# Local output projection as three f32r products of high and low parts

### Which function is being tuned?

```python
def local_attn(x, Wqkv, Wout):
    b, n, _ = x.shape
    nw = n // W
    qkv = x @ Wqkv.T
    q, k, v = jnp.split(qkv, 3, axis=-1)
    ...
    sim = jnp.einsum('bhnid,bhnjd->bhnij', q, ke) * SCALE
    ...
    attn = jax.nn.softmax(sim, axis=-1)
    o = jnp.einsum('bhnij,bhnjd->bhnid', attn, ve)
    o = o.transpose(0, 2, 3, 1, 4).reshape(b, n, H * DH)
    return o @ Wout.T
```

### What was edited?

`OT` becomes two tiles of f32r: `OThi`, the copy of the bank by ScalarE, and `OTlo`, the bank less `OThi`, by VectorE. `WoT` is split in the same way once: the high part by ScalarE behind the first 12 projection groups of batch row 0, the low part by GpSimd behind that. TensorE makes three products where it made one (high by high, high by low, low by high) and waits for the low values where it waited for the copy; ahead of the first batch row's scores it waits for the low weights. VectorE makes the low values at the start of the next tile's turn; those of a batch row's last tile stand ahead of the last low part (`li.low(dve, b + 1, 3)`) of the next row's tiles. Four small tiles are allocated earlier.

```diff
-        OT = s.sb("OT", [P, HP * P])
+        OThi, OTlo = s.sb("OThi", [P, HP * P], F32R), s.sb("OTlo", [P, HP * P], F32R)
+        Wohi, Wolo = s.sb("Wohi", [P, HP, C], F32R), s.sb("Wolo", [P, HP, C], F32R)
...
         def gpsimd(pool):
...
+            pool.wait_ge(wohi_made, 1)
+            pool.tensor_tensor(flat(Wolo[:]), flat(WoT[:]), flat(Wohi[:]).bitcast(F32), ALU.subtract).then_inc(wolo_made, 1)
...
         def scalar(act):
...
+                    if first and n == GH - 1:
+                        act.wait_ge(w_loaded, 16)
+                        act.activation(flat(Wohi[:]), flat(WoT[:]), ACT.Copy).then_inc(wohi_made, 1)
...
-                        act.activation(OT[:], bank_v[:], ACT.Copy).then_inc(oT_made, 1)
+                        act.activation(OThi[:], bank_v[:], ACT.Copy).then_inc(oT_made, 1)
...
         def vector(dve):
...
+            def low_values(i):
+
+                dve.wait_ge(oT_made, i + 1)
+                dve.tensor_tensor(OTlo[:], bank_v[:], OThi[:].bitcast(F32), ALU.subtract).then_inc(oTlo_made, 1)
...
                 for t in range(TB + 3):
                     v = t - 3
+                    if 0 <= v < TB - 1 or last and v == TB - 1:
+                        low_values(b * TB + v)
...
                         li.low(dve, b + 1, 2)
+                        low_values(b * TB + TB - 1)
                         li.low(dve, b + 1, 3)
...
         def tensor(pe):
...
                 if first:
-                    pe.wait_ge(w_loaded, 16)
+                    pe.wait_ge(wolo_made, 1)
                     pe.wait_ge(ln_made, 1)
...
-                        pe.wait_ge(oT_made, i + 1)
+                        pe.wait_ge(oTlo_made, i + 1)
...
-                        for p in range(HP):
-                            ins = pe.matmul(bank_o[:, 0:C], OT[:, P * p:P * (p + 1)], WoT[:, p], start=(p == 0), stop=(p == HP - 1))
+                        products = [(o, w, p) for o, w in ((OThi, Wohi), (OThi, Wolo), (OTlo, Wohi)) for p in range(HP)]
+                        for n, (o, w, p) in enumerate(products):
+                            ins = pe.matmul(bank_o[:, 0:C], o[:, P * p:P * (p + 1)], w[:, p], start=(n == 0), stop=(n == len(products) - 1))
```

More of the change, by code:

```diff
@@ L725, in windowed_attention @@
         WoT = s.sb("WoT", [P, HP, C])
-        OT = s.sb("OT", [P, HP * P])
+        k["gam"], k["nk"], k["NK"], k["NV"] = s.sb("gam", [P, CC]), s.sb("nk", [P, HP]), s.sb("NK", [P, HP * H]), s.sb("NV", [H, IN])
+        OThi, OTlo = s.sb("OThi", [P, HP * P], F32R), s.sb("OTlo", [P, HP * P], F32R)
+        Wohi, Wolo = s.sb("Wohi", [P, HP, C], F32R), s.sb("Wolo", [P, HP, C], F32R)
         outb = s.sb("outb", [P, 2, C])
@@ L758, in windowed_attention @@
         pT, pTe = s.sb("wpT", [P, H, P]), s.sb("wpTe", [P, HP, P])
-        k["gam"], k["nk"], k["NK"], k["NV"] = s.sb("gam", [P, CC]), s.sb("nk", [P, HP]), s.sb("NK", [P, HP * H]), s.sb("NV", [H, IN])
         bank_v, bank_o = ps[6], ps[7]
@@ L770, in windowed_attention @@
         pv_done, oT_made = s.sem("w_pv"), s.sem("w_oT")
+        oTlo_made, wohi_made, wolo_made = s.sem("w_oTlo"), s.sem("wohi_made"), s.sem("wolo_made")
         projected, z_made, out_made = s.sem("w_projected"), s.sem("z_made"), s.sem("out_made")
```

### What did one profiled run look like?

How to read it: one execution, slowest core, us unless ns; L and a number is a source line. 1 busy time by engine, 2 the same in 40 slices (tenths; PEclk the granted TensorE clock), 3 DMA queues, 4 the chain that set the end, 5 groups by cost and what they waited for, 6 DMA issues and landing times.

```text
span 898.1 us, 20074 instructions
## 1 busy us (share of the span) xinstructions
PE 828.4 (92%) x7374; PEld 721.1 (80%) x7374; DVE 516.2 (57%) x1501; ACT 517.9 (58%) x2088; POOL 254.6 (28%) x217
## 2 busy tenths in 40 slices
PE   7999988998999699898899988999899898998995
PEld 6789978997999699777788777887788777886774
DVE  1567876676776566843445344454676654544553
ACT  2677757866885688365664457545565345633331
POOL 1143313322231344103340123401243015654000
PEclk8999999999999899998999999999999999999997
DMA  9611100010010010200011000100011003220000
GB/s 263 222 42 36 36 14 20 28 36 12 24 35 35 1 37 24 72 1 1 26 33 40 1 1 31 38 30 1 2 38 48 13 2 124 72 66 24 7 7 12
DMA packets 31686, 34.92 MB, mean 39 GB/s; under 512 B 4144, under 2 KB 29808, under 8 KB 31600
## 3 DMA queue, kind: packets, MB, share of 16 engines
q1 hardware_dynamic: 29920, 30.80, 10.5%
q0 software_dynamic: 960, 2.62, 0.9%
q10 hardware_dynamic: 720, 0.39, 0.2%
HBM read 16.50 MB, written 13.11 MB: 33 GB/s over the span
## 4 chain that ended last, share of the span: by engine, by line
PE 77%; DVE 13%; ACT 5%; issue 3%; DMA 1%; DVEq 0%; POOL 0%; SPq 0%
PE psum L1263 14%; PE psum L685 13%; PE psum L649 8%; PE psum L1371 6%; PE psum L1294 4%; PE psum L1393 4%; PE psum L1401 3%; PE psum L630 3%; PE psum L1350 3%; ACT cross_probs L402 2%; PE psum L581 2%; PE psum L1301 2%; PE psum L665 2%; PE psum L1646 2%; PE psum L597 2%
## 5 line engine op out<-in xcount | busy, mean ns | idle before, releaser
L402 ACT ACTIVATE cross_probs<-psum,cross_mx 128x77 f32<-128x77 f32 x512 | 159.3, 363 | 59.9 <-DVE cross_mx L490 59.7
L849 POOL TENSOR_TENSOR window_E<-window_E,window_wrc 128x768 f32<-128x768 f32 x64 | 92.6, 1466 | 254.1 <-DVE window_wrc L1179 247.3
L322 POOL TENSOR_TENSOR cross_probs<-cross_probs,cross_rc 128x1232 f32<-128x1232 f32 x32 | 72.4, 2261 | 224.6 <-DVE cross_rc L556 224.6
L402 ACT ACTIVATION_READ_ACCUMULATOR cross_probs<-psum,cross_mx 128x1 f32 x512 | 124.5, 245 | 0.0
L896 ACT ACTIVATE window_E<-psum,window_wmx 128x192 f32<-128x192 f32 x256 | 103.8, 441 | 30.0 <-DVE window_wmx L1129 30.0
L685 PE MATMUL psum<-cross_Uhi,cross_pThi 128*128 128x256 f32 x320 | 93.2, 291 | 5.4 <-DVE cross_pTlo L498 5.4
L685 PE MATMUL psum<-cross_Uhi,cross_pTlo 128*128 128x256 f32 x320 | 90.5, 283 | 0.0
L685 PE MATMUL psum<-cross_Ulo,cross_pThi 128*128 128x256 f32 x320 | 90.5, 283 | 0.0
L685 PEld LDWEIGHTS psum<-cross_Uhi,cross_pThi 128*128 128x128 f32 x320 | 61.1, 191 | 7.2 <-issue 4.9
L920 ACT ACTIVATE window_wpT<-psum 128x512 f32<-128x512 f32 x64 | 34.8, 594 | 55.2 <-PE psum L1350 55.1
L1129 DVE TENSOR_REDUCE window_wmx<-psum 128x4 f32<-128x768 f32 x64 | 58.2, 951 | 13.5 <-PE psum L1301 12.9
(11 more groups left out here) (248 smaller groups left out, 1959.1 us busy)
## 6 DMA issues: line engine op xcount, KB each, us to landing
all_XR<-x SPq DMA_DIRECT2D x4, 1024.0 KB, 13.2
x_rows<-cross_x1b SPq DMA_DIRECT2D x32, 128.0 KB, 1.7
all_XR<-cross_x1b SPq DMA_DIRECT2D x32, 128.0 KB, 2.0
z_rows<-all_XR SPq DMA_DIRECT2D x32, 128.0 KB, 1.7
out<-window_outb SPq DMA_DIRECT2D x32, 128.0 KB, 1.7
window_Wst<-WqkvT SPq DMA_DIRECT2D x1, 1536.0 KB, 6.3
cross_WqT<-xWqT SPq DMA_DIRECT2D x1, 1024.0 KB, 13.8
cross_Wo<-xWo SPq DMA_DIRECT2D x1, 1024.0 KB, 14.7
```

What stands on the lines that cost most here:

```text
L322: pool.tensor_tensor(pr, pr, cols(rc[:, t % 2], M), ALU.mult).then_inc(probs_made, 1)
L402: ins = act.activation(probs[:, t % 4, at], banks_s[j][:, M * hd - c0:M * (hd + 1) - c0], ACT.Exp, bias=mx[:, t % 2, hd:hd + 1], accum_out ...
L849: pool.tensor_tensor(e, e, cols(rc[:, t % 2, 4 * g:4 * g + 4], 3 * W), ALU.mult).then_inc(probs_made, 1)
```

### How long did it take before?

| what | value |
|---|---|
| median of three runs | 897.97 us (895.39 to 902.75) |
| profiled execution, its own time | 899.91 us |
| its span | 898.1 us |
| mean granted clock of TensorE | 0.976 |
| TensorE busy, share of the span | 828.4 us, 92% |
| VectorE busy | 516.2 us, 57% |
| ScalarE busy | 517.9 us, 58% |
| GpSimd busy | 254.6 us, 28% |
| TensorE's share of the chain that ended last | 77% |
| local projection (L1371), first and last start | 429.0 and 803.3 us |
| longest wait of TensorE for VectorE's copy of the side probabilities (L1157) | 2.5 us |
| granted clock, 414 to 418 us | 1.00 |
| granted clock, 422 to 424 and 424 to 428 us | 0.50 |
| granted clock, 428 to 432 us | 0.98 |
| scores of a tile (L1294, 16 recorded products) at full clock | 1.16 us |

### Faster or slower?

The edit cost 2.7% of the run time.

| | before | after |
|---|---|---|
| median | 899.75 us (895.39 to 902.75, 4 runs) | 924.53 us (922.43 to 925.56, 4 runs) |
| ratio | | 1.0273, 95% interval 1.0232 to 1.0315 |
| span of the profiled execution | 898.1 us | 923.8 us |
| mean granted clock of TensorE | 0.976 | 0.96 |
| TensorE busy | 828.4 us | 835.8 us |

The kernel is 24.8 us slower, 2.7%. The last two rows are worked out from the granted clock: a stretch counts 2 x (1 - clock) x its length; the local stage is taken from 370 us to 870 us.

What follows compares the result with a forecast made beforehand. TensorE was taken to bound the local stage. Terms: -8.7 (projection) + 3.3 (batch boundaries) + 3.1 (weight split) + 2 (half clock) + 0.4 (last tile) = +0.1 us, so 898 us, range 892 to 903.

Steps and rivals of the forecast that it cites:

- TensorE bounds a tile, and twelve f32r products take 1.52 us instead of 1.83: Local stage projection: twelve f32r products replace four f32 ones, 0.31 us less per tile, 8.7 us over 28 tiles.
- Inside a batch the pass is hidden, since VectorE is idle there: Low-value pass behind ScalarE's copy costs nothing inside a batch; TensorE still has scores and transposes ahead of the projection.
- What a wait costs: Half clock on the score products after the weight-split wait ahead of the first batch's scores: about 2 us more.
- Batch boundaries, 1.1 us each: At three batch boundaries TensorE starts the projection 1.4 us later, 1.1 us net each, 3.3 us in all.
- Ahead of the first scores, 3.1 us and 2 more for the clock: Splitting weights before the first batch's scores: about 3.1 us new idle TensorE, then about 2 us from half clock.
- The pass takes 0.59 us: VectorE's added pass for the low values, behind ScalarE's copy in each tile, was taken as about 0.59 us.
- The strongest way to slower: Last two batches: VectorE, busy with search and naming, reaches low values late, 16 tiles x 0.6 us, 908 us; slower 0.06.

### Why the kernel became slower, and the prediction was wrong

The prediction was 898 us, within 892 to 903, with 6% for a slowdown of over 1%; measured were 924.53 us, 2.7% slower.

**The main cause** is VectorE's pass for the low values. It stands in an in-order queue, behind and ahead of passes that TensorE waits for: added alone to the otherwise unchanged kernel it cost 22.5 us (899.75 to 922.26), while the twelve products and the split weights without it cost 3.0 us (902.77). With the pass alone TensorE waits 15.0 us more in all: for the low values and for two routing passes behind them, less the waits for ScalarE that were there before. About half of the whole change's 24.8 us is not the waits themselves but half clock: the changed kernel has 30.5 us more of it than the kernel before (73.8 against 43.3), and with idle products put into the waits 34.0 us fewer brought 15.1 us (924.53 to 909.46), 0.44 us each. By that price the 30.5 us come to about 13 us, an estimate; of the 15.1 us, 4.6 were gained at two places where the kernel before is at half clock too.

Point by point:

- *TensorE bounds a tile, and twelve f32r products take 1.52 us instead of 1.83.* Right: 1.53 us at full clock. But this was counted for 28 tiles. Ten intervals between tiles of the changed kernel show it. Even with the pass left out it was sixteen, and part was handed back in waits for VectorE's copy of the side probabilities (11.1 us against 8.6) and in more time at half clock (34.1 us of the local stage against 17.1).
- *Inside a batch the pass is hidden, since VectorE is idle there.* This is the step that failed. It holds for the plain tiles of rows 0 and 1, from which it was read. It does not hold in the middle and at the end of these rows, where the routing renews its guess. At the end the pass stands behind three routing passes that wait for ScalarE's logarithm: the copy is ready at 474.32 us and the pass begins at 476.6. In the middle the pass stands ahead of the one that TensorE needs, and the wait grows from 1.83 to 2.43 us. These four places cost 10.4 us in the changed kernel, the half clock behind them included. In the search row each of four tiles was 0.4 us slower instead of 0.3 faster. TensorE does not wait for late low values there. By the trace the pass pushes a small pass of the search under one of GpSimd's, where it takes 1.35 us instead of 0.53, and TensorE waits 0.43 us for the count behind it. The last four tiles of the last row, where the pass stands behind statistics of gathered tokens, cost 6.4 us together, 2.0 of them also without the pass.
- *What a wait costs.* Half clock was counted once, behind the start, at 2 us. The change has 12 stretches at half clock in the local stage where the kernel before has 4. Before, the wait of 1.83 us in the middle of rows 0 and 1 left the clock at 1.00; the 2.43 us after it did not, and in row 0 the projection behind it took 2.78 us. Which waits bring half clock is no fixed matter: with the pass alone in the kernel, the 2.43 us in row 1 left the clock at 1.00. The Trainium skill, "TensorE: Matmul & The Clock Gate", section "HAM oscillation — how this bites in real kernels", describes this loss, an idle gap of TensorE and then work at half speed, once for each gap, and counts half of the time at half clock as lost. The runs here agree in kind, though not each gap brings it, and the size measured is 0.44 us per microsecond at half clock.
- *Batch boundaries, 1.1 us each.* The delay was right in kind: 1.8 us of waiting at the first. With the half clock behind it the three row changes cost 6.9 us, not 3.3. With the idle products in the waits, the first and the third cost 1.1 us, the forecast's figure; the second cost 2.9, with 6.8 us at half clock in it where the kernel before has 3.4.
- *Ahead of the first scores, 3.1 us and 2 more for the clock.* Right in kind and too small: the wait was 4.25 us, as GpSimd's subtraction took 2.34 us and not 1.95 and 0.73 us of the wait was there before; with 6.8 us at half clock it came to 6.1 us by the traces. Moving the split six projection groups ahead brought 7.1 us (924.53 to 917.46).
- *The pass takes 0.59 us.* It took 0.69. The row had two shapes in it ("+1 forms", 512 and 256 columns), and a mean over both was read as that of the larger, which takes 0.68 us there.
- *The strongest way to slower, the last two rows late by 16 x 0.6 us, 908 us.* The direction was there, in a part of those tiles only (0.7 us in each of four search tiles with the pass alone, 0.4 beside the shorter products), and in the search not by this way: TensorE waited for the count and not for the low values. The larger part of the loss lay elsewhere.

What stays open: how the 22.5 us of the pass divide between its places, as no run had the pass at one of them only, and what decides behind which wait the clock falls.

### What carries over to other kernels?

A pass that fits into an engine's mean idle time still has a place in that engine's queue: before adding one, follow the chain of waits through every kind of tile, the renewals and the row changes too, and look at what stands ahead of it and what is pushed behind it. Price a new wait of TensorE with the half clock that may follow it: here about half of 24.8 us was that. And a saving per tile on the bounding engine counts only for the tiles in which nothing else is next in line, half of them here.

### What did the runs show of the hardware?

- The clock's fall is not decided by the length of a wait alone. In the middle of rows 0 and 1 a wait of 1.83 us left it at full speed in the kernel before, and in the kernel with the products but without the pass the same wait was followed by half clock in both rows (2.63 us for the products in row 0). Longer waits were also seen without it: 2.43 us in the middle of row 1 with the pass alone, and 2.54 us for the side probabilities in rows 0 and 1 with the idle products elsewhere, where the kernel before has half clock in both rows. So a kernel can lose a microsecond in one place without any new wait. What decides was not tried.
- Half clock has about the same price when nothing in the kernel changes. Of 13 executions of the kernel before, the fastest (893.88 us) had a mean granted clock of 0.984 and the three slowest (904.41 to 904.52 us) 0.970; that is 28.5 and 54.2 us at half clock, and 0.41 us for each.
- A VectorE pass over four elements per partition took 1.35 us. In the search row the change pushes `window_cand`, with two SBUF inputs, into the time in which GpSimd runs. The timeline of after, 678 to 683 us:

```profile
677.94 2.89 POOL L854 TENSOR_TENSOR window_E<-window_E,window_wrc 128x768 f32<-128x768 f32 x2 [4.61 <-DVE window_wrc L1195]
...
678.89 0.69 DVE L1096 TENSOR_TENSOR window_OTlo<-psum,window_OThi 128x512 fp32r<-128x512 f32 x1
...
679.50 1.35 DVE L1023 TENSOR_TENSOR window_cand<-window_prefix,local_bits 128x4 int32<-128x4 int32 x1
```

  And in that of before, 660 to 662 us:

```profile
660.81 0.53 DVE L1015 TENSOR_TENSOR window_cand<-window_prefix,local_bits 128x4 int32<-128x4 int32 x1
```

  Its median is 164 ns. All four such tiles of after have 1.34 to 1.35 us. GpSimd's two passes end at about 679.4 and 680.83 us, and the small pass at 680.85, with the second. In the kernel before it starts at 660.81 and takes 0.53 us, to 661.34, the end of GpSimd's first pass (659.86, one of two in 2.89 us). The low-value pass, with one input in PSUM, keeps its 0.69 us under the same GpSimd pass. The Trainium skill, "SBUF — State Buffer", section "SBUF: two separate sides", says that a VectorE operation with two SBUF inputs and a GpSimd operation that reads SBUF take one port pair for a whole instruction each, and the later one blocks; these times agree. It was not tested by itself.
- GpSimd's subtraction of 1,024 columns into f32r took 2.34 us, 2.3 ns per column; its scaling of 768 columns took 1.47 us, 1.9 ns per column.
